# A state-space convolution with a LoRA-routed linear layer: the first head's linear layer in fp32, and the set-up reordered

### What is the reference?

```python
# u = x: (128, 64, 1024); per head h, N = 64 modes
K = 2 * einsum('hn,hnl->hl', Cs, exp(dtA[:, :, None] * arange(L))).real
y = irfft(rfft(K, 2L) * rfft(u * mask, 2L))[..., :L] + u * mask * D
y = y * mask
# linear layer on y, T x 1024
base = y @ W_base.T + b_base                  # 1024 -> 1024
logits = y @ W_router.T                       # 8 experts
rw, sel = top_k(logits, 2); w = onehot(sel) weighted by softmax(rw)
h = einsum('td,erd->ter', y, A)               # 8 x 16
out = x + base + einsum('ter,te,eor->to', h, w, B) * 2.0
```

### Which lines change?

In head 0 the linear layer is done with plain fp32 matmuls straight from `ym` and the unsplit weights, in 24 products instead of 72, and head 0's y is no longer split. Chunk 0 of it stands ahead of the input product of head 1; the rest, with the router's bank 2 and bank 0 ahead of bank 1, stands ahead of the convolution of head 1. The warming transposes behind the set-up and in head 0 are gone. The low words of the weights are now made behind the fp32 products that read the words (`words_used`), most of them behind head 0's routing; head 1 waits for them chunk by chunk. The coefficients and taps of the first group come ahead of the first states; the masks are built between later states. The loads of the biases, the LoRA matrix and x come after the first tables. Left out of the diff are a removed constant and the new semaphore's declaration.

```diff
--- before.py
+++ after.py
@@ -292,7 +293,8 @@
                                  ALU.subtract).then_inc(s_lo_ready, 1)
 
         def low_y(engine, i, j, half):
-            engine.wait_ge(y_hi_ready, 2 * i + half + 1)
+
+            engine.wait_ge(y_hi_ready, 2 * i + half - 1)
             c = slice(half * HALF, (half + 1) * HALF)
             engine.tensor_tensor(y_lo[:, j % 2, c, :], ym[:, c, :], y_hi[:, j % 2, c, :].bitcast(F32),
                                  ALU.subtract).then_inc(y_lo_ready[half], 1)
@@ -343,21 +345,23 @@
             for u in range(HALF, NC):
                 load_unit(u)
             load_xt(1, 1)
-            sp.dma_start(b2_words[:], b2).then_inc(b2_in, 16)
-            sp.dma_start(bias_rows[:], bass.AP(b_base.tensor, 0, [[0, P], [1, O]])).then_inc(bias_in, 16)
+            sp.wait_ge(u_lo_ready, 1)
+            load_xt(2, 2)
             sp.wait_ge(pad_stored, 16)
             store_k(0)
+            sp.wait_ge(comb_ready, 1)
+            load_tab(1)
             sp.wait_ge(k_stored, 32)
             load_toep(0, 0)
-            sp.wait_ge(comb_ready, 1)
-            load_tab(1)
             load_toep(1, 1)
             load_tab(2)
-            for h in range(UNROLL):
+            sp.dma_start(bias_rows[:], bass.AP(b_base.tensor, 0, [[0, P], [1, O]])).then_inc(bias_in, 16)
+            load_x(0, 0)
+            sp.dma_start(b2_words[:], b2).then_inc(b2_in, 16)
+            sp.wait_ge(u_lo_ready, 2)
+            load_xt(3, 3)
+            for h in range(1, UNROLL):
                 load_x(h, h)
-            for h in range(2):
-                sp.wait_ge(u_lo_ready, h + 1)
-                load_xt(h + 2, h + 2)
 
             def head(i, j, g=None, last=False):
                 if j == 1 and not last:
@@ -562,6 +566,7 @@
             group_decay(0)
             preload(ACT.Sin)
             group_sincos(0)
+            weight_high(0)
 
             re_rows, im_rows = comb[0:N, 0, 0, :], comb[0:N, 1, 0, :]
             act.wait_ge(powers_ready, 2)
@@ -576,23 +581,24 @@
             act.activation(tab[0:N, 0, LAM_IM:LAM_IM + 1], im_rows[:, P:NPOS], ACT.Copy).then_inc(early_tab, 1)
             act.activation(tab[N:P, 0, LAM_IM:LAM_IM + 1], im_rows[:, P:NPOS], ACT.Copy,
                            scale=-1.0).then_inc(early_tab, 1)
-            weight_high(0)
+            weight_high(1)
+            weight_high(2)
             act.wait_ge(early_tab, 5)
             first_state(0)
             cross_terms(0, 0, 1)
-            cross_terms(0, 0, 2)
             act.wait_ge(cur_whole, 1)
             first_mults(2, 3)
-            cross_terms(0, 0, 3)
+            cross_terms(0, 0, 2)
             act.wait_ge(tab_chain, 2)
             first_mults(3, 4)
-            cross_terms(0, 0, 4)
+            cross_terms(0, 0, 3)
             split_state(0, 0)
             act.wait_ge(tab_chain, 4)
             for half in range(2):
                 act.activation(tab[half * N:(half + 1) * N, 0, FCOL:FCOL + NPOS],
                                comb[0:N, half, 0, FCOL:FCOL + NPOS], ACT.Copy).then_inc(tab_loaded[0], 16)
             act.wait_ge(tab_loaded[0], 32)
+            cross_terms(0, 0, 4)
             split_f(0)
             cross_terms(0, 0, 5)
             cross_terms(0, 0, 6)
@@ -601,25 +607,15 @@
             act.wait_ge(tab_loaded[1], 32)
             split_g(1)
             split_f(1)
-            split_y(0, 0, 0)
-            split_y(0, 0, 1)
-            weight_high(1)
+            weight_high(3)
             first_state(1)
-            for c in range(1, 3):
-                weight_high(2 * c)
-                cross_terms(1, 1, c)
-                weight_high(2 * c + 1)
-            weight_high(NC - 2)
-            weight_high(NC - 1)
-            split_state(1, 0)
-            act.wait_ge(b2_in, 16)
-            act.activation(b2_hi[:], b2_words[:], ACT.Copy, scale=SCALING).then_inc(b2_hi_ready, 1)
-            act.wait_ge(const_ready, 7)
-            act.activation(parity_r[:], parity[:], ACT.Copy).then_inc(parity_ready, 1)
+            cross_terms(1, 1, 1)
             split_u(2, 2, 32)
+            cross_terms(1, 1, 2)
             act.wait_ge(tab_loaded[2], 32)
             split_g(2)
             split_f(2)
+            split_state(1, 0)
 
             def head(i, j, t=None):
                 if i_left(i, 1):
@@ -637,13 +633,26 @@
                 if j == 0 and t is not None:
                     group_decay(t + 1)
                 if first:
+                    act.wait_ge(b2_in, 16)
+                    act.activation(b2_hi[:], b2_words[:], ACT.Copy, scale=SCALING).then_inc(b2_hi_ready, 1)
                     split_hw(i)
                 if i_left(i, 1):
                     split_y(i + 1, j + 1, 0)
                     split_y(i + 1, j + 1, 1)
                 if not first:
                     split_hw(i)
-                if i_left(i, 2):
+                if first:
+                    weight_high(4)
+                    first_state(2)
+                    cross_terms(2, 2, 1)
+                    weight_high(5)
+                    cross_terms(2, 2, 2)
+                    weight_high(6)
+                    split_state(2, 0)
+                    weight_high(7)
+                    act.wait_ge(const_ready, 7)
+                    act.activation(parity_r[:], parity[:], ACT.Copy).then_inc(parity_ready, 1)
+                elif i_left(i, 2):
                     early_states(i + 2, j + 2)
                 if i_left(i, 3):
                     loads = 16 * (H // 2) if t is None else 32 * t + 32 + 16 * ((j + 1) // 2)
@@ -751,7 +760,9 @@
                                   ALU.subtract).then_inc(k_ready, 1)
 
             def weight_low(u):
+
                 dve.wait_ge(wt_hi_ready, u + 1)
+                dve.wait_ge(words_used, u + 1)
                 dve.tensor_tensor(w_lo[:, u, :], unit_words(u), w_hi[:, u, :].bitcast(F32),
                                   ALU.subtract).then_inc(w_lo_ready, 1)
 
@@ -764,21 +775,31 @@
                 dve.wait_ge(gf_hi_ready, 2 * i + 1)
                 dve.tensor_tensor(g_lo[:], ps_h[:, 0:P], g_hi[:].bitcast(F32), ALU.subtract).then_inc(g_lo_ready, 1)
 
-            def state_step(i, j, c, g=None):
-                at = STATE_STEPS * i + 2 * (c - 1)
+            def state_open(i, j, c):
                 if c == 1:
                     dve.wait_ge(v_copied, i + 1)
                 else:
-                    dve.wait_ge(state_chain, at)
+                    dve.wait_ge(state_chain, STATE_STEPS * i + 2 * (c - 1))
                 dve.scalar_tensor_tensor(out=state[:, c, :], in0=state[:, c - 1, :],
                                          scalar=tab[:, j % UNROLL, LAM_RE:LAM_RE + 1], in1=v_chunk(c),
                                          op0=ALU.mult, op1=ALU.add).then_inc(state_chain, 1)
+
+            def state_close(i, c):
+                dve.wait_ge(state_chain, STATE_STEPS * i + 2 * c - 1)
+                dve.wait_ge(cross_ready, (NV - 1) * i + c)
+                dve.tensor_tensor(state[:, c, :], state[:, c, :], cross, ALU.add).then_inc(state_chain, 1)
+
+            def state_step(i, j, c, g=None):
+                state_open(i, j, c)
                 if g is not None:
                     for n in ANGLES_AT[c]:
                         angle_step(g, n)
-                dve.wait_ge(state_chain, at + 1)
-                dve.wait_ge(cross_ready, (NV - 1) * i + c)
-                dve.tensor_tensor(state[:, c, :], state[:, c, :], cross, ALU.add).then_inc(state_chain, 1)
+                state_close(i, c)
+
+            def mask_part(a, b):
+                wide = [P, b - a, P]
+                dve.tensor_tensor(mask_cols[:, a:b, :], len_rowf[:].unsqueeze(1).broadcast_to(wide),
+                                  chunk_pos[:, a:b].unsqueeze(2).broadcast_to(wide), ALU.is_gt).then_inc(masks_ready, 1)
 
             def mask_y(i, half):
                 dve.wait_ge(conv_done, 2 * i + half + 1)
@@ -898,53 +919,53 @@
             tt(s[5], s[7], mag, ALU.mult, 1)
             tt(s[1], s[1], s[2], ALU.subtract, 1)
             stt(s[4], s[4], -1.0, s[5], ALU.mult, ALU.subtract, 1)
-            dve.wait_ge(early_tab, 5)
-            state_step(0, 0, 1)
             stt(coef[:, 2, :], s[1], 2.0, inv, ALU.mult, ALU.mult, 1)
             stt(coef[:, 3, :], s[4], 2.0, inv, ALU.mult, ALU.mult, 1)
             stt(coef[:, 4, :], s[1], -2.0, inv, ALU.mult, ALU.mult, 1)
             settle(0)
             dve.wait_ge(d_in, 16)
             dve.tensor_copy(cur[:, 2:6, :], coef[:, 2:6, 0:GP]).then_inc(cur_whole, 1)
-            state_step(0, 0, 2)
-            dve.wait_ge(lens_ready, 1)
-            for c in (slice(0, HALF), slice(HALF, HALF + 2), slice(HALF + 2, NC)):
-                wide = [P, c.stop - c.start, P]
-                dve.tensor_tensor(mask_cols[:, c, :], len_rowf[:].unsqueeze(1).broadcast_to(wide),
-                                  chunk_pos[:, c].unsqueeze(2).broadcast_to(wide), ALU.is_gt).then_inc(masks_ready, 1)
```

(158 more changed lines are left out.)

### What did one profiled run look like?

How to read it: one execution, slowest core, us unless ns; L and a number is a source line. 1 busy time by engine, 2 the same in 40 slices (tenths; PEclk the granted TensorE clock), 3 DMA queues, 4 the chain that set the end, 5 groups by cost and what they waited for, 6 DMA issues and landing times.

```text
span 1210.1 us, 22471 instructions
## 1 busy us (share of the span) xinstructions
PE 1188.7 (98%) x6614; PEld 1146.1 (95%) x6614; DVE 788.4 (65%) x2393; ACT 646.4 (53%) x1560; POOL 539.0 (45%) x516
## 2 busy tenths in 40 slices
PE   6899999999999999999999999999999999999998
PEld 5799999999999999999999999999999999999998
DVE  7966666666666665766666666666667666666563
ACT  6754556455464554555455474554555455464450
POOL 1264544446264364534446364354534546354331
PEclk8999999999999999999999999999999999999999
DMA  6432332332332332332332332332332322322310
GB/s 251 133 118 70 120 119 64 122 117 66 122 113 70 121 112 71 121 108 74 122 106 76 122 103 79 121 99 83 121 98 84 122 96 86 122 95 87 122 40 35
DMA packets 57798, 124.32 MB, mean 103 GB/s; under 512 B 6576, under 2 KB 31920, under 8 KB 57776
## 3 DMA queue, kind: packets, MB, share of 16 engines
q1 hardware_dynamic: 57632, 123.53, 31.2%
q0 software_dynamic: 144, 0.52, 0.2%
HBM read 81.46 MB, written 33.69 MB: 95 GB/s over the span
## 4 chain that ended last, share of the span: by engine, by line
PE 95%; DVE 3%; ACT 1%; DMA 0%; issue 0%; SPq 0%; DVEq 0%; ACTq 0%
PE ps_base L1033 66%; PE ps_y L1019 7%; PE ps_base L1045 7%; PE ps_u L1009 6%; PE ps_y L1026 6%; DVE w_lo L755 1%; PE ps_h L1040 1%; PE ps_h L1001 1%; DVE small L688 0%; DVE state L781 0%; DMA tab<-comb 0%; DVE theta L736 0%; DVE state L773 0%; DMA par<-in_prm_dram 0%; PE ps_h L1053 0%
## 5 line engine op out<-in xcount | busy, mean ns | idle before, releaser
L1033 PE MATMUL ps_base<-w_hi,y_hi 128*128 128x384 f32 x1512 | 522.4, 346 | 2.4 <-DVE slots L830 2.4
L1033 PE MATMUL ps_base<-w_lo,y_hi 128*128 128x384 f32 x1512 | 512.6, 339 | 0.0
L1033 PE MATMUL ps_base<-w_hi,y_lo 128*128 128x384 f32 x1512 | 511.9, 339 | 0.0
L1033 PEld LDWEIGHTS ps_base<-w_hi,y_hi 128*128 128x128 f32 x1512 | 284.4, 188 | 7.3 <-issue 2.7
L291 POOL TENSOR_TENSOR s_lo<-state,s_hi 128x384 fp32r<-128x384 f32 x126 | 163.4, 1297 | 283.6 <-ACT s_hi L530 281.1
L1033 PEld LDWEIGHTS ps_base<-w_lo,y_hi 128*128 128x128 f32 x1512 | 284.7, 188 | 0.0
L1033 PEld LDWEIGHTS ps_base<-w_hi,y_lo 128*128 128x128 f32 x1512 | 284.8, 188 | 0.0
L297 POOL TENSOR_TENSOR y_lo<-ym,y_hi 128x512 fp32r<-128x512 f32 x63 | 85.0, 1349 | 316.9 <-ACT y_hi L546 316.9
L781 DVE TENSOR_TENSOR state<-state,ps_y 128x128 f32<-128x128 f32 x384 | 110.1, 287 | 145.0 <-ACT ps_y L525 142.7
L524 ACT ACTIVATE ps_y<-state,tab 64x128 f32<-64x128 f32 x384 | 139.7, 364 | 101.6 <-DVE state L781 97.9
L546 ACT ACTIVATE y_hi<-ym 128x512 fp32r<-128x512 f32 x128 | 78.9, 633 | 146.6 <-DVE ym L786 146.6
(11 more groups left out here) (151 smaller groups left out, 1620.8 us busy)
## 6 DMA issues: line engine op xcount, KB each, us to landing
xt_slot<-in_xt_dram SPq DMA_DIRECT2D x64, 512.0 KB, 3.8
slots<-in_x_dram SPq DMA_DIRECT2D x64, 512.0 KB, 3.6
out_dram<-slots SPq DMA_DIRECT2D x63, 512.0 KB, 2.9
toep<-k_dram SPq DMA_DIRECT2D x64, 128.0 KB, 3.2
tab<-comb SPq DMA_DIRECT2D x126, 64.8 KB, 3.0
w_words<-in_w_all_dram SPq DMA_DIRECT2D x8, 580.0 KB, 9.2
b_words<-in_b_dram SPq DMA_DIRECT2D x1, 512.0 KB, 13.1
bias_rows<-in_b_base_dram SPq DMA_DIRECT2D x1, 512.0 KB, 13.8
```

What stands on the lines that cost most here:

```text
L1033: mm = pe.matmul(ps_base[s][:, 0:SEG[s + 1] - SEG[s]], y[:, j % 2, c, :], w[:, c, SEG[s]:SEG[s + 1]], start=(c == 0 and n == 0), stop=(c = ...
```

### How fast was the old version?

| | before |
|---|---|
| time, median of 3 | 1212.04 us |
| profiled execution, its own time | 1211.83 us |
| its span | 1210.1 us |
| TensorE (PE) busy | 1188.7 us, 98% |
| VectorE (DVE) busy | 788.4 us, 65% |
| ScalarE (ACT) busy | 646.4 us, 53% |
| GpSimd (POOL) busy | 539.0 us, 45% |
| chain of waits, by engine | PE 95%, DVE 3%, ACT 1% |
| granted clock of PE in 40 slices of the span | 0.8 in the first (0 to 30 us), 0.9 or more in all others |

### What was expected?

TensorE bounds from 70 us on, so the start of head 2's convolution counts: about 70.5 us, 2.5 us sooner, with similar half-clock loss behind a new hole. Sum: gain of 1 to 2.5 us, so 1210.2 us, range 1206.0 to 1212.8.

### What happened to the run time?

New time over old: 1.0026, so close to no change.

The kernel after takes 1214.02 us (median of 11 executions, 1213.44 to 1215.48) against 1211.31 us for the kernel before in the same runs (median of 11): 1.0026 times as long, 95% interval 1.0018 to 1.0033. Forecast were 1210.2 us and a small gain; it is 2.7 us slower, and the time lies above the range.

A forecast was written before the change was run, and what follows sets the result against it.

The forecast's parts named there:

- TensorE alone would gain: Up to head 1's linear layer: fp32 products' 4 us more paid back by transposes and waits; start 56 to 57, not 62.94.
- the earlier taps bring 1 us: Ahead of the first head's convolution: taps made earlier were to bring about 1 us.
- VectorE's queue takes most of the gain back: Ahead of head 2's late states: six w_lo, 1.3 to 1.5 us each; TensorE hole of 4 to 5 us.
- The term that was mis-sized, and the step at which the prediction failed,: Head 2's states at 69 to 70.5 us, its convolution at about 70.5, 2.5 us sooner than before.
- 1.48 us of low splits of y gone: VectorE, ahead of head 2's late states: it loses 1.48 us of y_lo work.
- some 4 us of new waits: VectorE, ahead of head 2's late states: new waits for head 1's input product and its convolution, some 4 us.
- 1 to 1.7 us of half clock would only move from one hole to the other: TensorE: the 1 to 1.7 us clock loss after the 2.40 us hole; a similar loss moves behind the new hole.
- The way named for a slower kernel: Products of 0.75 us delay head 1's convolution 1.5 us, half clock behind a longer hole costs 3; ends 1214; slower 0.08.
- The rival of the whole: Head 0's plain fp32 products are the loss; with some left out the end moves 3 us and more; no chance given.

### Why was the prediction wrong?

The main cause of the measured outcome: the change makes the first head quicker on TensorE but puts splits of the weights ahead of and between the states of head 2, for which TensorE waits: the last six of the eight low splits on VectorE, and the last four high splits on ScalarE, two of which cost time. These states were done at 73.96 us instead of 69.01. TensorE, which had been 2.50 us ahead at 60 us, stood for 4.11 us, started the convolution of head 2 at 74.77 instead of 72.99 us and ran it and the input product behind it at half clock, 1.64 us longer. That makes 3.42 us, against a span longer by 3.6 us. With six of the low splits replaced by a fill with zeros, states and convolution both came 2.84 us sooner, and the last transpose of head 1 2.21 us sooner (84.05 against 86.26). The kernel then took 1.0012 times the time of before (1.0003 to 1.0022), the changed one 1.0026 (1.0018 to 1.0033): the intervals overlap, so that the chain leads to the end is shown by the traces and, less surely, by the time.

Point by point:

- That TensorE alone would gain. The step held in direction: head 1's linear layer started at 60.44 us instead of 62.94. The fp32 products cost 0.65 us each (42 recorded halves in 13.64 us of the chain of waits, 21 products), the low end of what was assumed. But 56 to 57 us were forecast for that start. It was reached, at 57.04, only in the run that added 22 warming transposes and reordered GpSimd.
- That the earlier taps bring 1 us. The product of the taps came 1.06 us sooner, the first convolution only 0.34: it waits for head 0's second half of states, whose high words start at 28.29 us in the changed kernel and at 28.28 before.
- That VectorE's queue takes most of the gain back. Right in mechanism, a hole of 4 to 5 us on TensorE with half clock behind it included (measured 4.11 us). **The term that was mis-sized, and the step at which the prediction failed,** is the time of the states of head 2: "I expect them at 69 to 70.5, with the split behind them the convolution at about 70.5". 73.96 and 74.77 us were measured. The terms named for it, 1.48 us of low splits of y gone and some 4 us of new waits, added to the 69.0 of before, already give 71.5, and nothing was named that brings it to 70.5. The new waits were 2.78 us; three things were missing.
- First, work of VectorE priced from a stretch in which GpSimd left it alone. The low split of weight chunk 2 was counted at 1.3 to 1.5 us and took 3.51, the low split of y ahead of it 1.57 instead of 0.7, beside GpSimd's own low split of y and its bias addition (2.80 us from 55.98): 3.0 us, as much as the 2.98 by which the second cross terms of head 2 (ScalarE's part of a state step) were late. With the bias addition moved behind, that split of the weights took 1.35 us and the convolution of head 2 began 2.26 us sooner. The Trainium skill, GPSIMD Engine Reference, section Specifications, has GpSimd share its SBUF interfaces with VectorE and names instructions with two SBUF inputs as those that contend; the trace agrees, as the low split of the weights is a subtraction of two SBUF tensors and took 3.51 us beside the bias addition and 1.35 without it.
- Second, ScalarE. Its high splits of weight chunks 4 to 7 had moved behind the first head as well, two of them between the second and the third cross terms of head 2. That stretch took 4.99 us instead of 3.03, and with VectorE's splits replaced by fills it still took 4.87 while VectorE waited 0.91 us for ScalarE. The prediction has no term for it.
- Third, TensorE's clock ahead of the states. The 36 warming transposes behind the taps had taken 5.73 us before, partly at the lower clock (0.82 over 20 to 25 us), and led up to the convolution with 0.27 us of idle. In the changed kernel, whose clock was 0.97 there, they took 4.15 us, and 2.06 us of idle followed. The second half of the convolution and the first fp32 products fell to half clock (0.76 over 29 to 36 us), and VectorE waited 3.12 us for the input product of head 1. With 58 transposes the clock there was 1.00 and all behind came 1.7 us sooner, up to the convolution of head 2; but an execution with 36 of them and 2.01 us of idle also showed 1.00 and the same shift, so that the transposes did it is not shown.
- That 1 to 1.7 us of half clock would only move from one hole to the other. It did not move, it came on top: the hole ahead of head 1 stayed (3.46 us, then 3.3 us at half clock; before 2.40 and 3.4), and the new one added its own 1.64 us.
- The way named for a slower kernel, which would end at 1214 us: fp32 products of 0.75 us push the convolution of head 1 out by 1.5 us, and half clock behind a longer hole costs 3 us. The measured 1214.02 us meets that number by luck. The products took 0.65 us, the convolution of head 1 came 2.20 us sooner than before, and the half clock behind the new hole cost 1.64 us; with six of the 24 products left out the kernel took 1.0027 times the time before, no better than with them.

The rival of the whole is that the fp32 head itself costs the time. The run with six products left out speaks against it, and so does one that keeps the fp32 head and the order of VectorE and ScalarE, but has 22 more warming transposes, GpSimd's tables ahead of its low y and bias addition, and 18 matmuls of head 1 moved into the hole: it was back at 1.0006 times the time before (0.9996 to 1.0015), clear of the changed kernel's interval. Each of the three alone gave 0.2 to 1.3 us (ratios 1.0024, 1.0015, 1.0016), with intervals that overlap that of the changed kernel, so how the loss divides among them is known only roughly. Not tried is another order of the splits themselves, behind the late states or spread over VectorE's 3.12 us of waiting; ScalarE's high splits would have to move with VectorE's low ones.

### What carries over to other kernels?

When work leaves the bottleneck engine, list the engine that feeds it at the point where the bottleneck will next ask, and give every instruction of that list its start, with the neighbour engines' work drawn beside it: here the feeding engines were 4.9 us late while the bottleneck engine's own ledger showed a lead. List every engine of the chain: with VectorE's splits made short, ScalarE's high splits still held the states. A filler that is counted in instructions (36 transposes) is only right for the clock at which it was tuned; it has to be recounted when anything ahead of it moves. And a shift of the path by 1 to 2 us is worth nothing before the next hole and its clock are looked at: two of the runs moved the decisive convolution forward by 1.7 and 2.3 us and gained nothing or took 2 us more: 22 more warming transposes (1.7 us, time as before them), and GpSimd's bias addition put later (2.3 us).

### What did the runs show of the hardware?

- A subtraction of two SBUF tensors of 128x1160 on VectorE took 1.35 us alone, 1.77 and 2.43 us beside GpSimd's table and low-y work, and 3.51 us beside GpSimd's addition of two 128x1024 tensors, which itself took 2.80 us instead of 2.40. Filling the same 128x1160 with zeros took 1.02 us with 0.19 us of idle ahead of it, so hardly less than the subtraction.
- Behind holes of 2.06, 2.40, 3.46, 4.11 and 4.17 us TensorE ran 3.3 to 5.9 us at the lower of its two levels (1.2 GHz; the 512-column matmuls show 0.63 us instead of 0.39), beginning up to 1.6 us after it had resumed. It is not certain: behind holes of 2.01 and 2.14 us the clock stayed at 1.00. With the same 36 transposes, and 2.06 and 2.01 us of idle behind them, one profiled execution showed 0.76 over 29 to 36 us and another 1.00, and head 1's linear layer started 1.7 us apart (60.44 and 58.77). The Trainium skill, TensorE: Matmul & The Clock Gate, section What's actually happening, ties the clock to how busy the array has been recently and has the point of the change vary from run to run; these two executions differ as well, here in whether the clock fell at all. That this makes the two groups of times, some 1.6 us apart, is likely and was not shown.
- A plain fp32 matmul of 384 or 388 columns is recorded in two pieces and took 0.65 us from start to start, where three split ones take 0.53 us (3 times 0.176): the fp32 form costs 22% more time on TensorE at full clock and needs no splits.
